# Gated cross-attention block on eight cores: all four engine programs rewritten call by call, with more warming matmuls

## The diff under test

Nothing that is computed changes; the order does, and some waits. The loops over s give way to one list of calls per engine, from the first `t_first` to the tail. Ahead of that, the warming matmuls go from 10 to 22, the first `kv_transposes` comes after both folds of `a` and has five such matmuls before and five behind it. ScalarE copies five of the eight first `t` tiles and VectorE three (before: four each). The gates and a table load of ScalarE come later; GpSimd's first calls are reordered; the load of `rows` comes ahead of the second group's input.

```diff
-WARMING = 10
+WARMING = 22
+KEPT_WARM = 5
+        T0_ON_ACT = (0, 2, 4, 5, 6)
...
+            sp.dma_start(row[:, :, :], rows).then_inc(rows_in, 16)
             sp.dma_start(raw[:, GB:2 * GB, :], kv_in[:, GB:2 * GB, :]).then_inc(raw_in[1], 16)
             for i, w in enumerate((wvT, wo)):
                 sp.dma_start(w_vo[:, i, :, :], w).then_inc(wvo_in, 16)
-            sp.dma_start(row[:, :, :], rows).then_inc(rows_in, 16)
...
             def p_transposes(s, h):
+                if s == 0 and h == 0:
+                    pe.wait_ge(kvT_out, 4)
+                wait(pe, pT_lo_done, 2 * (s - 1) + h + 1)
                 pe.wait_ge(probs_done, 2 * s + h + 1)
...
+            def keep_warm(n):
+                for _ in range(n):
+                    pe.matmul(y_bank[:, :], ones[:, 0:P], ones[:, :], start=True, stop=True)
             pe.wait_ge(ones_done, 1)
-            for _ in range(WARMING):
-                pe.matmul(y_bank[:, :], ones[:, 0:P], ones[:, :], start=True, stop=True)
+            keep_warm(WARMING)
...
-                if m == 0:
-                    pe.wait_ge(ident_done, 1)
-                    kv_transposes(0)
+            keep_warm(KEPT_WARM)
+            kv_transposes(0)
+            keep_warm(KEPT_WARM)
             t_first(0)
...
-            scores(0, 0)
             t_first(6)
             t_first(7)
+            scores(0, 0)
             kv_transposes(1)
+            scores(0, 1)
             b_fold(0)
-            scores(0, 1)
+            b_fold(1)
             t_beside(1, 0)
-            b_fold(1)
+            scores(1, 0)
             t_beside(1, 1)
-            for s in range(1, GB + 2):
-                g, k = s // GB, s % GB
-                scores(s, 0)
-                t_beside(g + 1, 2 * k)
-                if s >= 2:
-                    u_half(s - 2, 0)
-                scores(s, 1)
-                p_transposes(s - 1, 0)
...
+            b_fold(2)
+            scores(1, 1)
+            p_transposes(0, 0)
+            p_transposes(0, 1)
+            t_beside(1, 2)
+            scores(2, 0)
+            t_beside(1, 3)
+            p_transposes(1, 0)
+            u_half(0, 0)
+            u_half(0, 1)
+            scores(2, 1)
...
+            u_half(14, 0)
             y_transposes(2)
             y_last(0, 0)
+            p_transposes(15, 1)
+            u_half(14, 1)
+            u_half(15, 0)
+            x_transposes(1)
             y_last(0, 1)
+            u_half(15, 1)
+            h_half(0, 0)
+            h_half(0, 1)
+            y_last(1, 0)
             r_product(1)
-            y_last(1, 0)
+            y_last(1, 1)
+            x_transposes(2)
+            x_transposes(3)
             h_half(1, 0)
...
@@ gpsimd @@
             rstd(0)
-            pool.wait_ge(mask_in, 16)
-            pool.tensor_scalar(mask_add ...).then_inc(mask_done, 1)
-            rstd(1)
-            scale_rows(0)
-            pool.wait_ge(gates_done, 1)
-            pool.tensor_scalar(b2_gated ...).then_inc(b2_done, 1)
-            for part in (shift_rows, rows_hi, rows_lo):
-                part(0)
+            b2_gate()
+            mask_rows()
+            scale_rows(0)
+            rstd(1)
+            scale_rows(1)
+            norm_half(0, 0)
+            shift_rows(0)
+            rows_hi(0)
+            norm_half(0, 1)
+            rows_lo(0)
...
```

More of the change, by code:

```diff
@@ new lines, in _ @@
+            scores(1, 1)
[8 more added lines that the diff above has]
+            scores(2, 1)
+            t_beside(1, 4)
+            scores(3, 0)
+            b_fold(3)
+            t_beside(1, 5)
+            scores(3, 1)
+            u_half(1, 0)
+            t_beside(1, 6)
+            p_transposes(1, 1)
+            p_transposes(2, 0)
@@ new lines, in _ @@
+            t_beside(1, 7)
+            kv_transposes(2)
+            p_transposes(2, 1)
+            u_half(1, 1)
+            scores(4, 0)
+            u_half(2, 0)
+            t_beside(2, 0)
+            scores(4, 1)
+            p_transposes(3, 0)
+            p_transposes(3, 1)
+            t_beside(2, 1)
+            u_half(2, 1)
+            scores(5, 0)
+            u_half(3, 0)
+            scores(5, 1)
+            p_transposes(4, 0)
+            t_beside(2, 2)
+            u_half(3, 1)
@@ new lines, in _ @@
+            p_transposes(4, 1)
+            scores(6, 0)
+            t_beside(2, 3)
+            p_transposes(5, 0)
+            scores(6, 1)
+            t_beside(2, 4)
+            y_quarter(0, 0)
+            t_beside(2, 5)
+            u_half(4, 0)
+            u_half(4, 1)
+            t_beside(2, 6)
+            scores(7, 0)
+            p_transposes(5, 1)
+            p_transposes(6, 0)
+            t_beside(2, 7)
+            scores(7, 1)
+            y_quarter(0, 1)
+            kv_transposes(3)
@@ new lines, in _ @@
+            u_half(5, 0)
+            scores(8, 0)
+            p_transposes(6, 1)
+            t_beside(3, 0)
+            u_half(5, 1)
+            scores(8, 1)
+            y_quarter(0, 2)
+            t_beside(3, 1)
+            scores(9, 0)
+            p_transposes(7, 0)
+            p_transposes(7, 1)
+            scores(9, 1)
+            t_beside(3, 2)
+            u_half(6, 0)
+            u_half(6, 1)
+            y_quarter(0, 3)
+            t_beside(3, 3)
+            scores(10, 0)
@@ new lines, in _ @@
+            t_beside(3, 4)
+            p_transposes(8, 0)
+            u_half(7, 0)
+            p_transposes(8, 1)
+            u_half(7, 1)
+            t_beside(3, 5)
+            p_transposes(9, 0)
+            scores(10, 1)
+            y_transposes(0)
+            u_half(8, 0)
+            u_half(8, 1)
+            scores(11, 0)
+            t_beside(3, 6)
+            p_transposes(9, 1)
+            y_quarter(1, 0)
+            scores(11, 1)
+            t_beside(3, 7)
+            u_half(9, 0)
@@ new lines, in _ @@
+            p_transposes(10, 0)
+            scores(12, 0)
+            y_quarter(1, 1)
+            u_half(9, 1)
+            scores(12, 1)
+            u_half(10, 0)
+            p_transposes(10, 1)
+            scores(13, 0)
+            p_transposes(11, 0)
+            x_transposes(0)
+            y_quarter(1, 2)
+            y_quarter(1, 3)
+            u_half(10, 1)
+            u_half(11, 0)
+            p_transposes(11, 1)
+            scores(13, 1)
+            p_transposes(12, 0)
+            scores(14, 0)
@@ L610, in _ @@
+            y_transposes(1)
+            u_half(11, 1)
+            p_transposes(12, 1)
+            u_half(12, 0)
+            p_transposes(13, 0)
+            r_product(0)
+            scores(14, 1)
+            y_quarter(2, 0)
+            scores(15, 0)
+            y_quarter(2, 1)
+            p_transposes(13, 1)
+            u_half(12, 1)
+            p_transposes(14, 0)
+            u_half(13, 0)
+            scores(15, 1)
             y_quarter(2, 2)
-            u_half(NB - 2, 0)
-            p_transposes(NB - 1, 0)
@@ L652, in kv_transposed @@
                 e = g % 2
+                wait(act, scores_done, 2 * GB * (g - 1))
+                if g == 0:
+                    act.wait_ge(cols_in, 16)
                 act.wait_ge(kvT_done, g + 1)
@@ L674, in t_beside @@
             def t_beside(g, p):
+                if p == 0:
+                    wait(act, scores_done, 2 * GB * (g - 1))
                 act.wait_ge(t_done, NC * (g - 1) + p + 1)
@@ L688, in pt_hi_half @@
             def pt_hi_half(s, h):
+                wait(act, u_done, 2 * (s - 1) + h + 1)
                 act.wait_ge(pT_done, 2 * s + h + 1)
@@ L692, in u_hi_half @@
             def u_hi_half(s, h):
+                if s == 2 * GB and h == 0:
+                    act.wait_ge(y_done, 1)
+                if s == NB - GB and h == 0:
+                    act.wait_ge(scores_done, 2 * (NB - GB))
                 act.wait_ge(u_done, 2 * s + h + 1)
@@ L752, in _ @@
             exp_half(0, 0)
+            b_hi_part(0)
             t_beside(1, 0)
             exp_half(0, 1)
+            b_hi_part(1)
             t_beside(1, 1)
[L756 to L802, removed]
-            r_hi_part(0)
@@ L804, in _ @@
-            pt_hi_half(NB - 1, 1)
-            u_hi_half(NB - 2, 1)
-            y_to_sbuf(2)
-            u_hi_half(NB - 1, 0)
+            exp_half(1, 0)
+            pt_hi_half(0, 0)
+            pt_hi_half(0, 1)
+            t_beside(1, 2)
+            exp_half(1, 1)
+            b_hi_part(2)
+            t_beside(1, 3)
+            pt_hi_half(1, 0)
+            exp_half(2, 0)
+            u_hi_half(0, 0)
+            u_hi_half(0, 1)
+            t_beside(1, 4)
+            exp_half(2, 1)
+            b_hi_part(3)
@@ new lines, in _ @@
+            t_beside(1, 5)
+            exp_half(3, 0)
+            u_hi_half(1, 0)
+            t_beside(1, 6)
+            pt_hi_half(1, 1)
+            pt_hi_half(2, 0)
+            t_beside(1, 7)
+            kv_transposed(2)
+            exp_half(3, 1)
+            pt_hi_half(2, 1)
+            u_hi_half(1, 1)
+            u_hi_half(2, 0)
```

(352 more changed lines are left out.)

212 lines of the change are left out of this document (45 added, 167 removed).

## The computation

```
def _L0_xattn_ref(features, masks, latents, ...):   # 16 heads of 64, D = 128, 64 + 64 keys
    x, lat = _layernorm(features, gm, bm), _layernorm(latents, gl, bl)
    q = lat @ Wq
    kv_input = concatenate([x, lat], axis=1)
    k, v = kv_input @ Wk, kv_input @ Wv
    alphas = softmax(where(kv_mask, (q * SCALE) @ k.T, -inf))      # per head
    return (alphas @ v) @ Wo

def _L0_ffn_ref(x, U1, V1, b1, U2, V2, b2):
    return (gelu((x @ U1) @ V1 + b1) @ U2) @ V2 + b2

x = x + tanh(g_xattn) * _L0_xattn_ref(ctx_1024, mask, _layernorm(x), ...)
x = x + tanh(g_ffn) * _L0_ffn_ref(_layernorm(x), ...)
```

## Baseline

| | |
|---|---|
| time, median of 3 runs | 157.52 us (156.93 to 158.4) |
| profiled execution: time, span of its slowest core | 159.1 us, 157.2 us |
| spans of the eight cores | 152.3 to 157.2 us |
| granted TensorE clock, mean of a core | 0.966 (core 2, the slowest) to 0.989 (core 7, the quickest) |
| busy, core 2: PE, PEld, ACT, DVE, POOL | 143.0, 127.6, 116.0, 111.9, 68.6 us |

### One profiled run, no edit

How to read it: one execution, slowest core, us unless ns; L and a number is a source line. 1 busy time by engine, 2 the same in 40 slices (tenths; PEclk the granted TensorE clock), 3 DMA queues, 4 the chain that set the end, 5 groups by cost and what they waited for, 6 DMA issues and landing times.

```text
span 157.2 us, 3051 instructions; the slowest of 8 cores (152.3 to 157.2 us)
## 1 busy us (share of the span) xinstructions
PE 143.0 (91%) x1060; PEld 127.6 (81%) x1060; DVE 111.9 (71%) x280; ACT 116.0 (74%) x401; POOL 68.6 (44%) x76
## 2 busy tenths in 40 slices
PE   6448987999999799999999999999999999999882
PEld 2137976999998699999999999999998988899441
DVE  1055887568898799989486766898789867445842
ACT  3015536589999999998899989787798996664650
POOL 1021196257461719644253735449753856012400
PEclk9975899699999999999999999999999999999999
DMA  3939980000000000000000000000000000000012
GB/s 46 155 137 180 281 306 14 2 2 4 0 0 0 0 4 0 0 2 0 4 0 0 4 0 2 2 6 0 0 0 0 4 0 0 0 4 0 4 63 67
DMA packets 3150, 5.09 MB, mean 32 GB/s; under 512 B 608, under 2 KB 1760, under 8 KB 3136
## 3 DMA queue, kind: packets, MB, share of 16 engines
q1 hardware_dynamic: 2704, 4.38, 10.4%
q10 hardware_dynamic: 432, 0.53, 1.7%
HBM read 4.38 MB, written 0.52 MB: 31 GB/s over the span
## 4 chain that ended last, share of the span: by engine, by line
PE 69%; DMA 9%; DVE 7%; ACT 6%; issue 5%; POOL 1%; SPq 1%; DVEq 0%; ACTq 0%; POOLq 0%
PE bank L368 16%; PE bank L311 12%; PE bank L312 11%; PE bank L313 11%; PE bank L405 7%; DMA w_qk<-wkT 5%; PE bank L443 5%; ACT probs L684 4%; DMA mask_u<-mask 3%; PE bank L318 2%; DVE kv L859 2%; PE bank L486 1%; PE bank L513 1%; PE bank L499 1%; DVE pt_lo L907 1%
## 5 line engine op out<-in xcount | busy, mean ns | idle before, releaser
L1155 POOL TENSOR_TENSOR probs<-probs,rsum 128x512 f32<-128x512 f32 x32 | 33.2, 1042 | 49.4 <-DVE rsum L902 49.2
L684 ACT ACTIVATE probs<-bank,neg_max 128x128 f32<-128x128 f32 x128 | 45.9, 393 | 3.3 <-DVE neg_max L895 3.3
L368 PE MATMUL bank<-kvT,tT 128*128 128x128 f32 x256 | 33.9, 278 | 0.6 <-DVE tT L881 0.5
L368 PEld LDWEIGHTS bank<-kvT,tT 128*128 128x128 f32 x256 | 31.9, 193 | 2.0 <-issue 0.6
L684 ACT ACTIVATION_READ_ACCUMULATOR probs<-bank,neg_max 128x1 f32 x128 | 29.8, 233 | 0.0
L667 ACT ACTIVATE tT<-bank 128x512 f32<-128x512 f32 x28 | 17.3, 619 | 9.7 <-PE bank L313 9.5
L907 DVE TENSOR_TENSOR pt_lo<-bank,pt_hi 128x512 fp32r<-128x512 f32 x32 | 21.5, 678 | 1.7 <-ACT pt_hi L690 1.6
L895 DVE TENSOR_REDUCE neg_max<-bank 128x4 f32<-128x512 f32 x32 | 22.1, 690 | 0.8
L311 PE MATMUL bank<-latT_hi,a_hi 128*128 128x256 f32 x64 | 20.9, 327 | 0.9 <-DVE latT_lo L865 0.9
L890 DVE TENSOR_TENSOR bank<-bank,mask_add 128x256 f32<-128x256 f32 x32 | 13.6, 425 | 10.4 <-PE bank L368 10.3
L690 ACT ACTIVATE pt_hi<-bank 128x512 fp32r<-128x512 f32 x32 | 20.0, 641 | 0.2 <-PE bank L405 0.2
(11 more groups left out here) (101 smaller groups left out, 280.0 us busy)
## 6 DMA issues: line engine op xcount, KB each, us to landing
w_qk<-wqT ACTq DMA_DIRECT2D x2, 256.0 KB, 7.8
raw<-kv_in SPq DMA_DIRECT2D x2, 256.0 KB, 7.1
w_qk<-wkT SPq DMA_DIRECT2D x2, 256.0 KB, 8.4
w_vo<-wvT SPq DMA_DIRECT2D x1, 512.0 KB, 6.7
w_vo<-wo SPq DMA_DIRECT2D x1, 512.0 KB, 8.6
raw<-kv_in SPq DMA_DIRECT2D x1, 512.0 KB, 9.5
x<-x_in SPq DMA_DIRECT2D x1, 512.0 KB, 9.6
out<-raw SPq DMA_DIRECT2D x3, 128.0 KB, 1.9
```

Source lines behind the costliest of these rows:

```text
L368: mm = pe.matmul(sc_bank[h][:, n * P:(n + 1) * P], tT[:, g % 2, k, 2 * c:2 * c + 2, :].rearrange("p h q -> p (h q)"), kvT[:, g % 2, k, :], ...
L684: mm = act.activation(probs[:, e, c, :], sc_bank[h][:, n * P:(n + 1) * P], ACT.Exp, bias=neg_max[:, e, c:c + 1], accum_out=sums[:, e, c:c ...
L1155: pool.tensor_tensor(v, v, rsum[:, s % 2, HB * h:HB * (h + 1)].unsqueeze(2).to_broadcast([P, HB, KV]), ALU.mult).then_inc(probs_done, 1)
```

## Expected

The prediction took TensorE to bound the kernel and summed 3 + 2 - 1.5 + 0.5 - 0.5, some 3.5 us off 157.5, to 154.0 us, with a range of 149.5 to 158.

## Measured

The edit saved 3.5% of the run time.

The kernel after takes 152.49 us (151.71 to 152.73) against 157.75 us before in the same runs: a ratio of 0.9648, with a 95% interval of 0.9608 to 0.9687, so 3.5% or 5.3 us less. In the profiled execution (152.51 us) the cores take 147.3 to 150.6 us, and the granted clock is 0.995 to 1.000 on all eight, where it was 0.966 to 0.989. Some executions, of several kernels here, were disturbed on a whole die and are left out.

What follows compares the result with a forecast made beforehand.

Steps and rivals of the forecast that it cites:

- A new order can win almost nothing there: Between about 30 and 136 us TensorE is busy nearly throughout at full clock, so reordering the same products gains almost nothing.
- 0.5 us for new waits: In the middle of the kernel, new waits were charged as a loss of 0.5 us.
- The clock, forecast at 2.5 to 3 us: At the head, added warming matmuls keep the clock up for work now run at half speed: 2.5 to 3 us gained.
- A further 2 us from an earlier second transpose: At the head, the second transposes start before 24.25 us, and the scores behind them sooner: about 2 us gained.
- The charge of 1.5 us for late probability transposes: GpSimd shifts and rounds the first rows between its first two normalisations, so early probability transposes wait: 1.5 us lost.
- The tail, 0.5 us: Part of the last attention product comes before the last element's product, the chain behind stays as long: 0.5 us gained.
- The strongest way to the other side: TensorE waits for ScalarE copies once per element, 0.4 us sixteen times: about 160 us; 0.12 chance for slower by over 1%.

## Review

### Why the prediction was right on the time and wrong on its source

The time, 154.0 us forecast and 152.49 us measured, was right in direction and inside the range of 149.5 to 158, but the gain came from where the prediction had none. That the sum came out near is in part luck.

**The main cause is the new order of the calls behind the head.** With the new order but the ten warming matmuls of before, the kernel took 153.55 us against 158.18 us: 2.7%, where the whole change gives 3.5%, although the clock stood at half speed for 3 to 10 us at the head of six cores and until 21 us on the two that took longest. With the warming alone and the old order it took 156.23 us, 1.1%. Both effects show in separate stretches. From the second transposes (`kv_transposes` of the second group of elements, at about 22 us) to the end of the last matmul the cores need 128.7 us before, 128.7 us with the warming alone, 124.7 us with the order alone and 124.9 us after (medians). "Order" covers the lists of all engines, the division of the `t` copies and the order of the loads; no run takes these apart.

**"A new order can win almost nothing there."** This is the step that failed. The prediction argued that TensorE was busy throughout the middle, 16.00 of 16 us in one stretch, and charged 0.5 us for new waits. One full stretch says nothing of the others: between 40 and 60 us TensorE idled 1.14 us, between 120 and 136 us 0.53 us, at a change of groups and in the last group. At the change the old loops have two calls between the third group's transposes and the `t` product that needs them, and TensorE waits 0.86 us there; the new order has four calls. In the last group TensorE waits for VectorE's copies `pt_lo`, which the old loop puts behind the mask and maximum of a newer element. With the new order up to element 11 and the old one behind it, the stretch from the second transposes on took 127.1 us: 1.6 us won in the fill (the start, where the later engines have no work yet) and the first three groups. Of this 1.07 us is the idle time between 40 and 60 us, and most of the rest is a wait at about 25 us, 0.5 us on four of the eight cores for VectorE's last copy of a first `t` tile and 0.3 us on two others for another copy of VectorE. The remaining 2.1 us, from there to the kernel after, belong to the last group and the tail: 1.26 us of longer steps behind `y_quarter`, the `pt_lo` waits for the most part (the profile counts 0.66 us of them as idle), and 0.54 us of work put behind the last attention product. Some 0.3 us of this part stay unplaced.

**The clock, forecast at 2.5 to 3 us, was right in its mechanism and too large.** The granted clock was 0.50 from 10 to 15 us before and is 1.00 after. But TensorE was busy only 3.71 of these 5 us: part of the half-speed stretch was spent waiting for weights and other engines. With the warming alone the second transposes start 0.9 us earlier (21.8 against 22.7 us, median), and the kernel gains 1.8 to 2.0 us. The second fall of the clock, beside which one core's stretch behind these transposes was 1.6 us longer before, is gone as well. Twenty-two matmuls without the later ten give 0.5% only.

**A further 2 us from an earlier second transpose didn't come.** Standardising the second group did become shorter, as the prediction wanted, 1.1 us on all cores against up to 3.1 us, GpSimd no longer working beside it. But these transposes start at 22.0 us after and at 21.8 us with the warming alone (medians). The prediction left out that the change puts the load of `rows` ahead of that group's input: the input lands at 18.0 us, where it landed at 16.2 us before, and the slow cores now wait for it. On the slowest core a copy of a `t` tile stands behind the statistics of that input, and TensorE idles 1.3 us for it.

**The charge of 1.5 us for late probability transposes wasn't paid.** From 26 to 32 us TensorE is busy 6.00 of 6 us on every core of the kernel after: calls of the second group fill the wait.

**The tail, 0.5 us, was right that the chain behind the last attention product stays as long, 9.9 us before and after.** The gain that it expected, from doing a part of that product earlier, isn't shown by itself: with the new start and the old end TensorE idles nowhere between 130 and 140 us, so that moving one part ahead frees nothing there. What the end gained lies ahead of the chain, the waits for `pt_lo` and the 0.54 us of feed-forward work that now comes behind the product.

**The strongest way to the other side**, TensorE waiting for ScalarE's copies once per element, doesn't show: between 40 and 136 us TensorE idles 0.07 us after. The errors partly cancel, which is the luck in the time: 5 us were forecast from the clock and the earlier transposes against 1.8 to 2.0 us measured for the warming, and a loss of 1.5 us from the order (0.5 less 1.5 and 0.5) against 3.8 us gained behind the second transposes.

### What to carry to other kernels

Read the idle time of the busiest engine in every stretch, above all where one group of work changes to the next and where the pipeline drains; a stretch that is full says nothing of these. In a program of fixed order, time can be won at such places by putting independent calls between the call that makes a tile and the call that needs it, and work with slack behind the product that heads the final chain. Measure a wait from start to start: where the ends of matmuls are modelled, idle time is too small (0.66 us for 1.26 us here). An order is a whole: the new head in front of the old loops was slower than before, and the new end behind the old middle gained nothing.

### What the runs showed of the hardware

The granted clock reads 1.00 in the first 10 us on the slowest core after, yet the warming matmuls run at two paces there. Ten of them take 4.45 us before, 0.43 us from start to start; after, 22 take 6.76 us, and the weight loads of the last twelve come in 2.47 us, some 0.21 us apart:

```profile
4.83 0.15 PEld L542 LDWEIGHTS bank<-tT 128*128 128x128 bf16 x1 [0.28 <-issue]
5.24 2.47 PEld L542 LDWEIGHTS bank<-tT 128*128 128x128 bf16 x12 [0.26 <-issue]
```

The trace's first record of the clock on this core, a rise, begins at 5.21 us, where the pace changes; the column has no record ahead of it and reads 1.00. On two cores of the run with the new order and ten warming matmuls the first record begins only at 21 us, and up to there equal products follow every 0.21 us, behind it every 0.12 us, while the column reads 1.00 throughout. The pace of equal matmuls therefore shows the half clock at the start of a program where the column does not.

VectorE's four standardising operations take 1.11 us alone and 2.1 to 3.6 us when GpSimd's elementwise work on rows in SBUF runs beside them; with the new head in front of the old loops they took 2.45 us more beside 3.14 us of GpSimd (1.27, 0.61 and 1.26 us). The Trainium skill, page "SBUF — State Buffer", section "SBUF: two separate sides", says that the two engines share a port pair, which a GpSimd instruction, or a VectorE instruction of certain kinds, locks for its whole length. The trace agrees in that the time lost is most of what GpSimd ran; that the lock is the cause no run here shows.
